# Layer 3's expert blocks: weights loaded per block and held stationary, scales moved to the gelu and the third weights

## The edit

The gate and up weights are no longer kept in SBUF. For each block SyncE reads the expert's number into a register and loads that expert's up weights, gate weights and gate scales (128 x 1028 floats, 526 KB) into one of three buffers, in front of the load of that block's x. These weights are now the stationary operand in four pieces of 128 columns and x, transposed, moves, so the products come out with the hidden index on the partitions; vy can serve as the stationary operand of the third matmul as it is. The transposes of vy, its copy and one stage of the loop are gone. The gate scale goes into the gelu as a scale per partition (four activations of 128 columns instead of one of 512), the up scale is multiplied into the third weights once, on GpSimd. The y product moves to another bank.

```diff
@@ attention_pool
-            for k in scales_at(h, (10, 13, 19)):
-                wt, n, e = SCALES[k]
-                G.wait_ge(sc_load[k % 2], 32 * (k // 2 + 1))
-                G.tensor_tensor(wt[:, e, :], wt[:, e, :], scb[:, k % 2, :], ALU.mult).then_inc(sc_done, 1)
+            if (e := batch_at(h, 10)) is not None:
+                if e == 0:
+                    G.wait_ge(*w2_sem.now())
+                G.wait_ge(sc_load[e % 2], 32 * (e // 2 + 1))
+                G.tensor_tensor(W1[:, e, :], W1[:, e, :], scb[:, e % 2, :], ALU.mult).then_inc(sc_done, 1)
+            if (e := batch_at(h, 19)) is not None:
+                G.wait_ge(sc_done, 2 * e + 1)
+                own = W1[:, e, :].rearrange("p (c d) -> p c d", c=HC)
+                G.tensor_tensor(own, own, svc[:, e * HC:(e + 1) * HC].unsqueeze(2).to_broadcast([P, HC, D]), ALU.mult
+                                ).then_inc(sc_done, 1)
...
@@ moe3_pe
-        for i in range(NBLK + 3):
+        for i in range(NBLK + 2):
             if i < NBLK:
                 PE.wait_ge(xb_load[i % 4], XB + 16 * (i // 4 + 1))
                 if i >= 1:
                     PE.wait_ge(xT_c, i)
-                if i >= 4:
-                    PE.wait_ge(y_c, i - 3)
                 PE.transpose(bank[0][:, 0:P], xb[i % 4][:, 0:D], ident[:]).then_inc(xT_m, 1)
             j = i - 1
             if 0 <= j < NBLK:
                 expert[j] = PE.value_load(bid[0:1, j:j + 1], min_val=0, max_val=NE - 1)
                 PE.wait_ge(xT_c, j + 1)
+                PE.wait_ge(vw_load[j % 3], 16 * (j // 3 + 1))
                 if j >= 1:
                     PE.wait_ge(vy_c, j)
-                own = bass.ds(expert[j], 1)
-                mm(bank[2][:], xT[j % 2][:], WB3[:, own, :].rearrange("p a n -> p (a n)")).then_inc(gate_m, 1)
-                mm(bank[1][:], xT[j % 2][:], WA3[:, own, :].rearrange("p a n -> p (a n)")).then_inc(up_m, 1)
+                for at, dst, done in ((T, bank[2], gate_m), (0, bank[1], up_m)):
+                    for f in range(HC):
+                        last = mm(dst[:, f * P:(f + 1) * P], vw[j % 3][:, at + f * P:at + (f + 1) * P], xT[j % 2][:])
+                    last.then_inc(done, 1)
             j = i - 2
-            if 0 <= j < NBLK:
+            if j >= 0:
                 PE.wait_ge(vy_c, j + 1)
                 if j >= 1:
-                    PE.wait_ge(vyT_c, j)
-                turned(bank[3], lambda q: vy[j % 2][:, q * P:(q + 1) * P]).then_inc(vyT_m, 1)
-            j = i - 3
-            if j >= 0:
-                PE.wait_ge(vyT_c, j + 1)
-                if i < NBLK:
-                    PE.wait_ge(xT_c, i + 1)
-                else:
                     PE.wait_ge(y_c, j)
                 own = bass.ds(expert[j], 1)
                 for f in range(HC):
-                    last = mm(bank[0][:, P:2 * P], vyT[j % 2][:, f, :],
-                              WC3[:, own, f * D:(f + 1) * D].rearrange("p a n -> p (a n)"),
+                    last = mm(bank[3][:, 0:P], vy[j % 2][:, f * P:(f + 1) * P],
+                              W1[:, own, f * D:(f + 1) * D].rearrange("p a n -> p (a n)"),
                               start=(f == 0), stop=(f == HC - 1))
                 last.then_inc(y_m, 1)
@@ moe3_act
-                A.activation(ge[j % 2][:], bank[2][:], ACT.Gelu_apprx_tanh).then_inc(ge_c, 1)
+                for f in range(HC):
+                    own = slice(f * P, (f + 1) * P)
+                    last = A.activation(ge[j % 2][:, own], bank[2][:, own], ACT.Gelu_apprx_tanh,
+                                        scale=vw[j % 3][:, 2 * T + f:2 * T + f + 1])
+                last.then_inc(ge_c, 1)
             j = i - 2
-            if 0 <= j < NBLK:
-                A.wait_ge(vyT_m, j + 1)
-                if j >= 2:
-                    A.wait_ge(y_m, j - 1)
-                A.copy(vyT[j % 2][:].rearrange("p f n -> p (f n)"), bank[3][:]).then_inc(vyT_c, 1)
-            j = i - 3
...
@@ moe3_sp
+        def weights(i):
+            own = bass.ds(S.value_load(bid[0:1, i:i + 1], min_val=0, max_val=NE - 1), 1)
+            S.dma_start(vw[i % 3][:], a["l3_vw"][:, own, :].rearrange("p a n -> p (a n)")).then_inc(vw_load[i % 3], 16)
+
+        S.wait_ge(*r6.at("bid", 0))
+        for i in range(3):
+            weights(i)
         S.wait_ge(x_sorted, 16 * 2 * NTT)
         for i in range(NBLK):
+            if i >= 3:
+                S.wait_ge(up_m, i - 2)
+                S.wait_ge(ge_c, i - 2)
+                weights(i)
             if i >= 4:
                 S.wait_ge(xT_m, i - 3)
                 S.wait_ge(di_x, i - 3)
```

More of the change, by code:

```diff
@@ L920, in build @@
     fence(dve2)
-    W3 = [sb(n, [P, NE, T]) for n in ("wv", "w", "w1")]
+    W1 = sb("w1", [P, NE, T])
+    svc = sb("svc", [P, NE * HC])
     XE = sb("XE", [P, NTT, D + 2])
@@ L964, in build @@
     S.dma_start(cosk[:], a["rope_k"].rearrange("p (c n) -> p c n", c=2)).then_inc(*w2_sem.one(16))
+    S.dma_start(svc[:], a["l3_svc"]).then_inc(*w2_sem.one(16))
     va_zero, va_ready, qs_zero = sem("attn_va_zero"), sem("attn_va_ready"), sem("attn_qs_zero")
@@ L1263, in attention_dve @@
                 xf3(b)
-    SCALES = [(wt, n, e) for wt, n in zip(W3, ("l3_sv", "l3_s", "l3_s1")) for e in range(NE)]
     sc_load = [sem(f"scale_load{k}") for k in range(2)]
     sc_done = sem("scale_done")
[L1269 to L1273, removed]
     def attention_pool():
@@ L1345, in attention_sp @@
                                     ).then_inc(bd_load, 16)
[L1346 to L1352, removed]
+            if (e := batch_at(h, 5)) is not None:
+                if e >= 2:
+                    S.wait_ge(sc_done, 2 * (e - 2) + 1)
+                S.dma_start(W1[:, e, :], a["l3_w1"][:, e, :]).then_inc(sc_load[e % 2], 16)
+                S.dma_start(scb[:, e % 2, :], a["l3_s1"][e:e + 1].to_broadcast([P, T])).then_inc(sc_load[e % 2], 16)
             if (b := batch_at(h, -15)) is not None:
@@ L1415, in build @@
         eng.wait_ge(x2_done, NB)
-        eng.wait_ge(sc_done, len(SCALES))
+        eng.wait_ge(sc_done, 2 * NE)
     ph4 = ExitStack()
@@ L1438, in build @@
     vy = [sb(f"vy{k}", [P, T], c=ph4) for k in range(2)]
-    vyT = [sb(f"vyT{k}", [P, HC, P], c=ph4) for k in range(2)]
+    vw = [sb(f"vw{k}", [P, 2 * T + HC], c=ph4) for k in range(3)]
     yb = [sb(f"yb{k}", [P, D], c=ph4) for k in range(YR)]
@@ L1519, in build @@
     XB, YB = 16 * (NBLK // 4), 16 * (NBLK // YR)
-    xT_m, xT_c, gate_m, up_m, vyT_m, vyT_c, y_m, y_c, ge_c, vy_c, di_c, di_x = (
-        sem(f"moe3_{n}") for n in ("xT", "xT_kept", "gate", "up", "vyT", "vyT_kept", "y", "y_kept", "gelu", "vy",
+    vw_load = [sem(f"moe3_weights{k}") for k in range(3)]
+    xT_m, xT_c, gate_m, up_m, y_m, y_c, ge_c, vy_c, di_c, di_x = (
+        sem(f"moe3_{n}") for n in ("xT", "xT_kept", "gate", "up", "y", "y_kept", "gelu", "vy",
                                    "dest", "dest_x"))
@@ L1534, in build @@
         + tuple(f"s{l}" for l in LANES))
-    WA3, WB3, WC3 = W3
     def mixer_pe(g):
@@ L1759, in moe3_act @@
                     A.wait_ge(y_out[j % YR], YB + 16 * (j // YR))
-                A.copy(yb[j % YR][:], bank[0][:, P:2 * P]).then_inc(y_c, 1)
+                A.copy(yb[j % YR][:], bank[3][:, 0:P]).then_inc(y_c, 1)
             for _ in range(ahead(i)):
@@ L1783, in moe3_dve @@
                 if j >= 2:
-                    V.wait_ge(vyT_m, j - 1)
+                    V.wait_ge(y_m, j - 1)
                 tt(vy[j % 2][:], ge[j % 2][:], bank[1][:], ALU.mult).then_inc(vy_c, 1)
@@ L1799, in moe3_pool @@
                                      ).then_inc(x_sorted, 16)
[L1800 to L1804, removed]
-    def moe3_sp():
+        for i in range(3, NBLK + 4):
+            j = i - 4
+            if j >= 0:
+                G.wait_ge(y_c, j + 1)
+                G.wait_ge(di_x, j + 1)
+                G.indirect_dma_start(y_scr, bass.IndirectOffsetOnAxis(ap=di[j % YR][:], axis=0), yb[j % YR][:], None
+                                     ).then_inc(y_out[j % YR], 16)
+    def moe3_sp():
+        def weights(i):
[4 more added lines that the diff above has]
+            weights(i)
         S.wait_ge(x_sorted, 16 * 2 * NTT)
         for i in range(NBLK):
+            if i >= 3:
+                S.wait_ge(up_m, i - 2)
+                S.wait_ge(ge_c, i - 2)
+                weights(i)
             if i >= 4:
@@ L1965, in _lay_out @@
     a["l3_rw"] = i["L3_ffn_router_w"]
-    a["l3_wv"], a["l3_w"] = i["L3_ffn_wv"].transpose(1, 0, 2), i["L3_ffn_w"].transpose(1, 0, 2)
+    scale = i["L3_ffn_s"].reshape(NE, HC, P).transpose(2, 0, 1)
+    a["l3_vw"] = np.concatenate([i["L3_ffn_wv"].transpose(1, 0, 2), i["L3_ffn_w"].transpose(1, 0, 2), scale], axis=2)
     a["l3_w1"] = i["L3_ffn_w1"].reshape(NE, HC, P, D).transpose(2, 0, 1, 3).reshape(P, NE, T)
-    a["l3_sv"], a["l3_s"] = i["L3_ffn_sv"][:, 0, :], i["L3_ffn_s"][:, 0, :]
+    a["l3_svc"] = i["L3_ffn_sv"].reshape(NE, HC, P).transpose(2, 0, 1).reshape(P, NE * HC)
```

## What the kernel has to compute

```python
def _L3_ffn_ref(inputs, router_w, wv, sv, w, s, w1, s1):
    E, K, D, F = 8, 2, 128, 512
    def _selected_matmul(inp, weight, scales, one_hot):
        wq = weight * scales
        all_out = jnp.einsum('mk,bkn->bmn', inp, wq)
        return jnp.einsum('bm,bmn->mn', one_hot, all_out)
    B, S, Dm = inputs.shape
    x = inputs.reshape(B * S, Dm)
    probs = jax.nn.softmax(jnp.dot(x, router_w), axis=-1)
    expert_gate, expert_index = jax.lax.top_k(probs, K)
    xb = jnp.repeat(x, K, axis=0)
    one_hot = jax.nn.one_hot(expert_index.reshape(-1), E, axis=0)
    v = _selected_matmul(xb, wv, sv, one_hot)
    y = jax.nn.gelu(_selected_matmul(xb, w, s, one_hot))
    out = _selected_matmul(v * y, w1, s1, one_hot)
    return jnp.sum(expert_gate.reshape(B, S, K, 1) * out.reshape(B, S, K, Dm), axis=2)
```

## The kernel as it stood

| | before |
|---|---|
| time, median of 3 runs | 1592.85 us (1589.89 to 1595.54) |
| the profiled execution's own time | 1589.15 us |
| its span | 1587.9 us |
| mean granted TensorE clock | 0.829 |
| TensorE busy | 1187.9 us (75%) |
| VectorE busy | 922.4 us (58%) |
| ScalarE busy | 731.0 us (46%) |
| GpSimd busy | 498.6 us (31%) |
| moved by DMA | 102.14 MB, mean 64 GB/s |

### Profiler output for the unedited kernel

One profiled execution on the slowest core, in us unless ns is written; L12 is line 12 of the kernel. 1 busy time (PEld: TensorE's weight loads), 2 busy tenths in 40 slices (PEclk: granted clock), 3 DMA queues, 4 the chain that ended last, 5 costly groups with the idle time before them and its releaser, 6 DMA issues.

```text
span 1587.9 us, 22121 instructions
## 1 busy us (share of the span) xinstructions
PE 1187.9 (75%) x6178; PEld 651.0 (41%) x6178; DVE 922.4 (58%) x2507; ACT 731.0 (46%) x1903; POOL 498.6 (31%) x478
## 2 busy tenths in 40 slices
PE   4201999965945878888888888867679989888970
PEld 3100777752422424424334333353135545545550
DVE  5642777767366688778778776544533343534214
ACT  4442666652310376666666665503223453343434
POOL 1275344414014343333433430217711121111120
PEclk7555999985965699979879886757789999999995
DMA  9411122230004133323332331001110001001005
GB/s 327 152 53 52 53 59 59 56 116 29 24 27 113 21 105 93 62 97 64 96 102 38 110 88 41 8 14 49 51 32 23 26 26 28 26 24 27 21 24 159
DMA packets 74211, 102.14 MB, mean 64 GB/s; under 512 B 15368, under 2 KB 52912, under 8 KB 73648
## 3 DMA queue, kind: packets, MB, share of 16 engines
q1 hardware_dynamic: 63744, 80.14, 18.6%
q0 software_dynamic: 9344, 20.07, 3.8%
q10 hardware_dynamic: 1008, 0.51, 0.1%
HBM read 71.32 MB, written 30.29 MB: 64 GB/s over the span
## 4 chain that ended last, share of the span: by engine, by line
PE 52%; DVE 18%; POOL 10%; issue 9%; ACT 7%; DMA 3%; SPq 1%; POOLq 0%; ACTq 0%; DVEq 0%
PE bank L101 47%; DVE qmax L1207 5%; POOL x_scr L1798 4%; POOL x_scr L659 4%; PE bank L195 3%; DVE hT L634 2%; DVE ub L98 2%; ACT ST L530 2%; POOL y_scr L664 1%; DMA yk<-y_scr 1%; ACT hg L555 1%; DVE X L92 1%; DVE yk L98 1%; PE bank L1698 1%; DVE xn_l L95 1%
## 5 line engine op out<-in xcount | busy, mean ns | idle before, releaser
L1207 DVE TENSOR_REDUCE qmax<-bank 128x1 f32<-128x512 f32 x512 | 329.1, 685 | 114.7 <-PE bank L101 110.0
L1153 ACT ACTIVATE ex<-bank 128x512 f32<-128x512 f32 x512 | 277.6, 594 | 183.8 <-PE bank L101 182.8
L101 PE MATMUL bank<-QS,KS 32*128 32x512 f32 x512 | 143.1, 550 | 63.1 <-DVE qmax L1207 54.7
L98 DVE SCALAR_TENSOR_TENSOR ub<-ST,decay,BXT 128x8 f32<-128x8 f32 x511 | 115.1, 225 | 97.2 <-ACT ST L530 78.7
L1803 POOL DMA_INDIRECT y_scr<-yb,di x72 | 70.2, 974 | 320.7 <-ACT yb L1760 316.0
L101 PE MATMUL bank<-KS,QS 24*128 24x512 f32 x512 | 152.4, 564 | 15.4 <-DVE qmax L1207 9.8
L530 ACT ACTIVATE ST<-ub 128x8 f32<-128x8 f32 x512 | 106.1, 207 | 125.5 <-DVE ub L98 105.7
L101 PE MATMUL bank<-ex,VA 128*32 128x512 f32 x1024 | 161.1, 707 | 0.0
L101 PEld LDWEIGHTS bank<-QS,KS 32*128 32x128 f32 x512 | 55.5, 202 | 209.4 <-ACT ex L1153 200.6
L92 DVE TENSOR_TENSOR vy<-ge,bank 128x512 f32<-128x512 f32 x72 | 49.5, 688 | 141.8 <-PE bank L101 125.5
L664 POOL DMA_INDIRECT y_scr<-yb,di x72 | 68.9, 957 | 112.1 <-ACT yb L561 109.8
(11 more groups left out here) (300 smaller groups left out, 2173.2 us busy)
## 6 DMA issues: line engine op xcount, KB each, us to landing
ST<-gate_d SPq DMA_DIRECT2D x32, 512.0 KB, 5.5
x_scr<-in_fill SPq DMA_DIRECT2D x2, 4680.0 KB, 18.6
xb<-x_scr SPq DMA_DIRECT2D x144, 65.0 KB
yk<-y_scr SPq DMA_DIRECT2D x16, 512.0 KB, 4.0
QS<-qhl SPq DMA_DIRECT2D x96, 64.0 KB
w<-in_l_w SPq DMA_DIRECT2D x16, 256.0 KB, 4.6
scb<-in_l_s SPq DMA_DIRECT2D x16, 256.0 KB, 5.8
y_scr<-yb,di POOLq DMA_INDIRECT x144
```

The source lines that it names most:

```text
L98: return V.scalar_tensor_tensor(out=o, in0=x, scalar=s, in1=y, op0=op0, op1=op1)
L101: return PE.matmul(o, l, r, start=start, stop=stop)
L1153: A.activation(ex[:, n % 8, :], se_bank[n % 3][:], ACT.Exp, scale=SM_SCALE).then_inc(ex_sem, 1)
L1207: V.tensor_reduce(qmax[:, b % 2, r, 4 * g + q:4 * g + q + 1], sc_bank[j % 3][:], AX_X, ALU.max).then_inc(mx_sem, 1)
```

## Measured

Change in run time: -2.4%.

The changed kernel takes 1547.8 us, median of 4 runs (1545.82 to 1553.41), against 1591.4 us for the kernel before in the same series: a ratio of 0.976, 95% interval 0.973 to 0.979, 43.6 us less. The forecast was 1556 us in a range of 1538 to 1592.

A forecast was written before the change was run, and what follows sets the result against it. The prediction took the tensor engine to bound the block stretch. It summed -43 us for transposes, -6 for the shared bank and 12 given back for gelu and transfers to -37: 1556 us, range 1538 to 1592.

The forecast's parts named there:

- TensorE sets the pace of the stage: In the stretch of Layer 3's 72 blocks the tensor engine is busy 43 to 48 of every 50 us and sets the pace.
- The transposes are worth 43 us: In the block loop, removing four transposes of vy saves 0.60 us of tensor engine time a block, 43 us in 72.
- The shared bank is worth 6 us: Separating x and y in the block loop removes 6.2 us of tensor engine idling before the third matmul.
- Gate and up in four pieces of 128 cost nothing: In each block, four passes of 128 columns take about as long as one of 512, so nothing was added.
- 12 us given back for gelu and transfers: In the block loop, waits on the four-piece gelu and on per-block transfers cost 12 us of the gain.
- The rival, transfers that make the kernel slower: Block loads of x behind 526 KB of weights take 5.55 us a block: +18 us, 1611 us; slower was given 0.11.
- mild case: Block transfers at 4.5 plus 1.5 us give 4.4 us a block, below the tensor engine's 4.7, and cost nothing.
- The lighter attention stage: In the attention stage 8 fewer multiplies and transfers are off the path, so no gain was counted.

## Looking back

### Why the prediction was right, and what in it was wrong

In what follows the stage is the time from the first to the last transpose of x in the 72 blocks, a slot the part of it from one such transpose to the next. In a dense slot TensorE also has three matmuls of 512 columns of another computation (the mixers), in a light one only one. "Stripped" is the kernel before without the transposes of vy, their copy, the extra stage of the loop and the bank shared by x and y.

**Outcome.** The forecast was 37 us less, and 43.6 us less were measured. The main cause is that TensorE no longer transposes vy (31 us of the stage) and no longer waits for a bank that x and y shared (28 us at full clock, 33 in the whole stage), of which the changed kernel gives back 26 us. The stage went from 375.4 to 340.8 us. The direction, the place and TensorE as the engine that sets the pace were right. The size was near in part by luck. The forecast's sum was -43 - 6 + 12; measured on the stage it is -31 for the transposes, -33 for the bank, +5 for the new form of gate and up, +21 for waits on gelu and transfers, and the first two overlap by 3: -35. The terms missed by 12, 27, 5 and 9 us, and the misses cancelled. The 9 us between 34.6 and 43.6 lie outside the stage: 2.1 us are the shorter end of the loop, the rest is no more than the scatter from profile to profile.

**TensorE sets the pace of the stage: right.** With the four transposes put back into the changed kernel, into columns that nothing reads, every slot that waited for nothing grew by 0.43 us, and the kernel took 1571.2 us, 0.991 of the kernel before where the changed kernel has 0.976. (The forecast took 63 blocks in about 340 us as 5.3 us a block, which is 5.4; from the first to the last transpose it is 5.29, so nothing hangs on it.)

**The transposes are worth 43 us: the mechanism right, the size 31.** The term was busy time, 37.9 us in 63 blocks, or 0.60 us a block. That is the length of a group with its overlapping tail; from the start of the transposes to the start of the next matmul the trace before has 0.43 us, and 72 times that is 31 us. On the stripped kernel, putting the transposes back alone made the stage 30.9 us longer (314.5 to 345.4). In the changed kernel the same edit made it only 17.8 us longer, since slots that wait for x hide the transposes.

**The shared bank is worth 6 us: the term that was furthest off; it is worth 28 to 33.** Idle time in front of the third matmul, 6.2 us, was taken for the bank's whole cost. The costlier wait stood elsewhere: the transpose of x had to wait for the copy of y from the same bank, at the end of the slot, and the gate matmul's weights were loaded only 0.9 us behind the transpose's, where in the same slot without the shared bank they follow after 0.22 us. In the kernel before it shows as the idle time in front of gate, more than twice that in front of the third matmul, which the forecast left out. 1200 to 1540 us:

```profile
L101 PE MATMUL bank<-w,xT 128*128 x128 | 71.4, 641 | 15.3 <-ACT xT L1742 11.9 <-issue 3.4
```

The name of the copy of xT there is inferred; the gate matmul does not wait for that copy. Putting the shared bank back alone, on the stripped kernel, made the stage 33.2 us longer (314.5 to 347.7) and light slots 0.60 us longer, with dense slots unchanged. Some 28 of the 33 us lie in slots that ran at full clock in both profiles. Within the stage the copy of vyT and the extra turn of the loop cost nothing that can be measured: a light slot of the kernel before is 1.04 us longer than the stripped one, 0.44 for the transposes and 0.60 for the bank. They were not tried alone. The extra turn shows behind the last transpose: 53.2 us to the end in the kernel before, 49.9 to 51.1 in all kernels without it.

**Gate and up in four pieces of 128 cost nothing: right within 5 us.** Their time from start to start is 1.78 us against 1.72, and dense slots show 5.37 us with the new form and 5.30 with the old: 0.07 us a block, 5 us in all. The weight loads, 16 records a block instead of 4, run beside the matmuls. The Trainium skill, page "TensorE: Matmul & The Clock Gate", section "Step-by-step: what each phase is for", says that TensorE's queue pulls weight loads ahead of matmuls in flight; this trace agrees: the loads of a block's gate and up begin 0.11 us before their first matmul, with the transpose of x, and all 16 are over after 1.87 us, while the matmuls run for 1.95 us (1301.52 and 1301.63 us).

**12 us given back for gelu and transfers: it was about 21.** The changed kernel's stage is 26.3 us longer than the stripped one's, and some 5 us of that are the form of gate and up. In slots at full clock the split nearly closes: 22.3 us in all, 18.3 that go when the per-block loads are left out together with the waits for gelu and up ahead of them, and 4.3 that stay, 0.07 us a slot, which is the form. Over the whole stage leaving the loads out gained 14.3 us, and one gelu for four 12.3 us; both act on one chain, gelu of block i-3, weights of block i, x of block i, transpose, and must not be added. The gelu in four pieces takes 1.14 us against 0.60 for one, where 1.06 was forecast.

**The rival, transfers that make the kernel slower: the mechanism is there, at a smaller price.** It asked for 8.3 us from the gelu to x, 5.55 us a block on average; its mild case had 6.0 us, 4.4 a block, and was put at no cost because TensorE's own mean was 4.7. In the changed kernel's trace a gelu ends at 1271.20 us, the load of x is issued 1.25 us later and lands 5.0 us after that: 6.2 us, the mild case. The step that failed is the comparison with a mean. TensorE needs 5.37 us in a dense slot but only 3.65 in a light one, so a chain worth 4.4 us a block is hidden in dense slots and shows in light ones, which stood near 4.1 us. All slots together average 4.80 us, not 5.55. And a wait of this kind costs more than its row: behind the late transpose the gate's load again comes 0.85 us after the transpose's own, so 3.9 us of TensorE's idle time put down to x (1200 to 1540 us) stand for 14 to 18 us of the stage.

```profile
L1695 PE MATMUL bank<-ident,xb 128*128 128x128 f32 x62 | 17.9, 288 | 4.2 <-DMA xb<-x_scr 3.9
```

**The lighter attention stage: no effect was forecast, none is shown.** The stage of the blocks began 4 us earlier, within the 15 us by which that start moved between profiles of one and the same attention stage.

### What to carry to other kernels

Take what a removed instruction saves from start to start of its neighbours in the timeline, in the stretch where it runs, and not from its group's busy time: here that was 31 us and not 43. A wait near the end of a loop's slot costs more than the idle time in front of the instruction that carries it, because what stands behind it in the queue starts late too (the next weights 0.9 us behind the waiting transpose's, against 0.22 to 0.55 us without a wait); look for it in slots with little work, where an instruction behind the wait starts late with "issue" or a name that it does not wait for. Compare a chain over other engines with the pace of the lightest slots, not with the mean: 4.4 us against 4.7 looked free and was not. When an operand moves from SBUF to a load per iteration, look at what the load waits for and at what is issued behind it: 65 KB behind 514 KB took 5.0 us. Loads freed from the late events of the loop, with the transfers kept, were not tried. And before two stages are compared, read the granted clock slot by slot: here it moved a difference of 33 us by 6 and one of 14 us by 4.

### What the runs showed of the hardware

- Behind a transpose that was released late, the next matmul's weights were loaded 0.85 to 0.92 us after the transpose's own, whether a bank's wait or a DMA had held it. Between the two stands the reading of the expert's number into a register. Whether that or the waits take the time was not tried. Behind transposes that did not wait it was 0.22 to 0.55 us in the slots read.
- Four float32 matmuls of 128 moving columns, each with its own weights, take 0.89 us from start to start, one of 512 takes 0.86 us, at a granted clock of 1.
- Four activations of 128 columns take 1.14 us, one of 512 takes 0.60 us.
- A transfer of 65 KB issued behind 514 KB on SyncE's queue took 5.0 us; transfers of 8 KB took 2.0 us (median).
- 514 KB in rows of 4 KB landed in 3.7 us while such a load ran in every slot, at 113 to 148 GB/s in the stretches read.
